# Mixture-of-experts FFN: the second weight chunk moves from plain tiles to seven-product pairs, and the work around the seam is put in another order

### What does this kernel compute?

```python
# 1: a shared expert and the two chosen of 8, by softmax of router_logits (cond_8)
rw = softmax(router_logits); w, sel = top_k(rw, 2); w = w / w.sum(-1)
def gemma_mlp(x, gate_w, up_w, down_w):
    return (gelu_tanh(x @ gate_w) * (x @ up_w)) @ down_w
c = sum_k w[b, k] * gemma_mlp(x, skill[sel[b, k]]) + gemma_mlp(x, shared)
# 2: one expert for each batch, chosen by the last token
logits = gelu(c[:, -1] @ Wp1 + bp1) @ Wp2 + bp2
s = argmax(softmax(logits))
r = gelu(c @ W1[s] + b1[s]) @ W2[s] + b2[s]
out = x + (c + 0.3 * (r @ Wo + bo))
```

### Which lines change?

HEAD falls from 2 to 1, so the head has four tiles instead of eight and there are two pairs more (46). The roundings, sums and remainders for the first pair's chunk, now chunk 1, are spread over tiles 1 to 3, each behind that tile's GELU. In the first pair the copies of its partial sums and its two sums come ahead of the last head tile's h rounding and h remainder, and of the split of the chunk's d. The softmax of the experts moves ahead of the first weights on VectorE; picking the experts (choose) follows in the third pair. The work beside the pairs is renumbered by two.

```diff
@@ -51,7 +51,7 @@
     MIX = 0.3
     QB = 32
     GROUPS = P // QB
-    HEAD = 2
+    HEAD = 1
     assert B == 2 and KH == 2 and H == CW and HALF == 512 and CHUNKS == 4 and B * E <= P
 
 
@@ -519,7 +519,7 @@
 
             def beside(n):
 
-                k = n - 9
+                k = n - 11
                 if k in (0, 2, 4, 6):
                     x1_hi(k)
                     x1_hi(k + 1)
@@ -578,6 +578,8 @@
                 A = turn[:, BANK_A[n % 2], :]
                 if before:
                     h_round(*before, 1)
+                else:
+                    sc.wait_ge(gelu_done, len(HEAD_TILES))
                 sc.wait_ge(m_done[1], n + 1)
                 sc.activation(turn[:, BANK_B, :], A, ACT.Copy).then_inc(a_seeded, 1)
                 sc.wait_ge(m_done[5], n + 1)
@@ -586,6 +588,9 @@
                 sc.activation(e_kept, turn[:, BANK_D, :], ACT.Copy).then_inc(e_saved, 1)
                 if before:
                     h_round(*before, 0)
+                else:
+                    h_round(0, 0, *HEAD_TILES[-1])
+                    hi(chunk_no(b, j, i // 2), "d")
                 sc.wait_ge(m_done[6], n + 1)
                 if n:
                     sc.wait_ge(gate1_done, n)
@@ -608,8 +613,8 @@
             last.then_inc(route_exp, 1)
             load_table(ACT.Gelu_apprx_tanh, 4)
 
+            sc.sem_inc(hi_done["g"], 1)
             x_hi(1)
-            sc.sem_inc(hi_done["g"], 1)
             hi(0, "u")
             x_hi(0)
             sc.wait_ge(x_split, KH)
@@ -617,14 +622,20 @@
             hi(0, "d")
             for n, (i, t) in enumerate(HEAD_TILES):
                 tile_gelu(i, t)
+                if n == 1:
+                    hi(1, "g")
+                elif n == 2:
+                    xs_hi(0)
+                    hi(1, "rs")
                 if n < 3:
-                    hi(1, ("g", "u", "d")[n])
-                if n >= 4:
-                    xs_hi(n - 4)
-                    hi(2, ("g", "rs", "nr", "u1")[n - 4])
-                    if n == 7:
-                        hi(2, "d")
-                h_round(0, 0, i, t)
+                    h_round(0, 0, i, t)
+                if n == 2:
+                    xs_hi(1)
+                    hi(1, "nr")
+                elif n == 3:
+                    xs_hi(2)
+                    hi(1, "u1")
+                    xs_hi(3)
             before = None
             for unit in PAIRS:
                 pair(*unit, before)
@@ -807,7 +818,9 @@
 
             def beside(n):
 
-                k = n - 2
+                if n == 2:
+                    choose()
+                k = n - 4
                 if k in (0, 1, 3, 5):
                     x1_turn((0, 1, None, 2, None, 3)[k])
                 elif k in (2, 4, 6, 7):
@@ -837,12 +850,13 @@
                 if before:
                     up0_product(*before)
                     h_rest(*before, 1)
-                prepare(C, i % 2, 0)
+                    prepare(C, i % 2, 0)
                 if n == SWITCH + 1:
                     take_moe(0, 1)
                 if before:
                     h_rest(*before, 0)
-                prepare(C, i % 2, 1)
+                if before:
+                    prepare(C, i % 2, 1)
                 beside(n)
                 ve.wait_ge(m_done[7], n + 1)
                 ve.wait_ge(e_saved, n + 1)
@@ -852,6 +866,11 @@
                 if n:
                     ve.wait_ge(gelu_done, gelu_no[b, j, i, 0])
                 ve.tensor_tensor(gate1, turn[:, BANK_D, :], b_kept, ALU.add).then_inc(gate1_done, 1)
+                if before is None:
+                    h_rest(0, 0, *HEAD_TILES[-1])
+                    prepare(C, i % 2, 0)
+                    lo(C - 1, "d")
+                    prepare(C, i % 2, 1)
                 prepare(C, i % 2, 2)
                 if n == LOGITS:
                     router_logits(0, turn[0:1, BANK_A[(n + 1) % 2], 0:E])
@@ -939,6 +958,8 @@
                 ve.wait_ge(route_dve, B + 4)
                 for b in range(B):
                     ve.max(top[:, b, :], prob[:, b, :]).then_inc(route_dve, 1)
+
+            def choose():
                 ve.wait_ge(route_dve, 2 * B + 4)
                 for b in range(B):
                     ve.max_index(top_i[:, b, :], top[:, b, :], prob[:, b, :]).then_inc(route_dve, 1)
@@ -962,6 +983,7 @@
             ve.wait_ge(route_dve, B)
             ve.tensor_scalar(neg[:, :], top[:, :, 0], -1.0, None, ALU.mult).then_inc(route_neg, 1)
             ve.memset(gain[:, :], 1.0).then_inc(route_dve, 1)
+            route()
 
             ve.wait_ge(w_loaded[0][0], 16)
             ve.tensor_copy(split_part(w_hi, 0, "g"), raw_part(0, "g")).then_inc(first_hi_done, 1)
@@ -973,33 +995,28 @@
             lo(0, "d")
             x_sums(0)
             x_sums(1)
-            ve.wait_ge(route_dve, B + 1)
             for n, (i, t) in enumerate(HEAD_TILES):
                 tile_product(i, t)
                 if n == 0:
                     x_sums(2)
                     x_sums(3)
-                elif n < 4:
-                    lo(1, ("g", "u", "d")[n - 1])
-                elif n == 4:
-                    w_sums(2, 0)
-                elif n == 5:
-                    w_sums(2, 1)
-                    w_sums(2, 2)
-                elif n == 6:
-                    lo(2, "rs")
-                elif n == 7:
-                    lo(2, "nr")
-                if n >= 4:
-                    xs_lo(n - 4)
-                h_rest(0, 0, i, t)
-                if n == 3:
-                    route()
-                elif n == 4:
-                    lo(2, "g")
-                elif n == 7:
-                    lo(2, "u1")
-                    lo(2, "d")
+                elif n == 1:
+                    w_sums(1, 0)
+                elif n == 2:
+                    w_sums(1, 1)
+                    w_sums(1, 2)
+                    xs_lo(0)
+                    lo(1, "rs")
+                if n < 3:
+                    h_rest(0, 0, i, t)
+                if n == 2:
+                    lo(1, "g")
+                    xs_lo(1)
+                    lo(1, "nr")
+                elif n == 3:
+                    xs_lo(2)
+                    lo(1, "u1")
+                    xs_lo(3)
             before = None
             for unit in PAIRS:
                 pair(*unit, before)
```

### Where does the old version spend its time?

The page is one execution under the profiler, slowest core; times in us unless marked ns, Lnnn a source line. Parts: engine busy times, 40 slices in busy tenths (PEclk is TensorE's granted clock), DMA queues, the critical chain, the costliest instruction groups (busy, mean ns, idle before and its releaser), DMA issues.

```text
span 432.5 us, 6496 instructions
## 1 busy us (share of the span) xinstructions
PE 426.4 (99%) x2008; PEld 354.4 (82%) x2008; DVE 358.8 (83%) x614; ACT 296.9 (69%) x530; POOL 11.6 (3%) x22
## 2 busy tenths in 40 slices
PE   7999999999999999999999999999999999999997
PEld 4888888888888888888888787888888888889897
DVE  4977889989998999879889888989899885668963
ACT  5556777676878777777777978688787866574350
POOL 3700000000000000000000000000000000000000
PEclk8999999999999999999999999999999999999999
DMA  7510761202211121112112021621211000014202
GB/s 248 155 49 24 146 195 48 75 26 57 66 50 48 49 75 43 54 50 66 34 49 74 30 60 58 124 86 49 73 39 36 3 0 0 2 48 87 75 0 99
DMA packets 43361, 27.57 MB, mean 64 GB/s; under 512 B 19808, under 2 KB 42592, under 8 KB 43328
## 3 DMA queue, kind: packets, MB, share of 16 engines
q1 hardware_dynamic: 42528, 26.36, 21.7%
q0 software_dynamic: 512, 0.66, 0.6%
q10 hardware_dynamic: 288, 0.14, 0.1%
HBM read 25.05 MB, written 2.10 MB: 63 GB/s over the span
## 4 chain that ended last, share of the span: by engine, by line
PE 96%; DMA 1%; ACT 1%; SPq 0%; issue 0%; DVE 0%; ACTq 0%
PE turn L1082 64%; PE acc L1082 31%; DMA xo<-in_x_dram 1%; PE acc L1225 1%; ACT L518 1%; PE acc L1267 0%; ACT turn L582 0%; ACT h_hi L573 0%; SPq L332 0%; SPq L338 0%; DVE xo L1027 0%; ACT rexp L515 0%; PE acc L1182 0%; PE turn L1182 0%; ACT nav L511 0%
## 5 line engine op out<-in xcount | busy, mean ns | idle before, releaser
L1082 PE MATMUL turn<-xT_hi,w_lo 128*128 128x512 f32 (+1 forms) x372 | 142.7, 384 | 0.2 <-ACT turn L582 0.2
L1082 PE MATMUL turn<-xT_lo,w_hi 128*128 128x512 f32 (+1 forms) x372 | 141.9, 381 | 0.0
L1082 PE MATMUL turn<-xT_hi,w_hi 128*128 128x512 f32 (+1 forms) x372 | 141.6, 381 | 0.0
L573 ACT ACTIVATE h_hi<-h 128x512 fp32r<-128x512 f32 x96 | 60.3, 628 | 44.7 <-DVE h L790 44.6
L800 DVE TENSOR_TENSOR h_lo<-h,h_hi 128x512 fp32r<-128x512 f32 x96 | 67.5, 704 | 19.2 <-ACT h_hi L573 17.4
L1082 PEld LDWEIGHTS turn<-xT_hi,w_lo 128*128 128x128 f32 x372 | 70.3, 189 | 15.0 <-ACT turn L582 1.4
L1082 PEld LDWEIGHTS turn<-xT_hi,w_hi 128*128 128x128 f32 x372 | 70.2, 189 | 13.5
L1082 PEld LDWEIGHTS turn<-xT_lo,w_hi 128*128 128x128 f32 x372 | 70.3, 189 | 12.9
L1082 PE MATMUL acc<-h_hi,w_lo 128*128 128x512 f32 x192 | 75.0, 390 | 0.0
L1082 PE MATMUL acc<-h_hi,w_hi 128*128 128x512 f32 x192 | 74.7, 389 | 0.0
L1082 PE MATMUL acc<-h_lo,w_hi 128*128 128x512 f32 x192 | 74.7, 389 | 0.0
(11 more groups left out here) (146 smaller groups left out, 458.5 us busy)
## 6 DMA issues: line engine op xcount, KB each, us to landing
w_raw<-n_L_cond_skill_gate_dram SPq DMA_DIRECT2D x16, 256.0 KB, 3.0
w_raw<-in_L_cond_skill_up_dram SPq DMA_DIRECT2D x16, 256.0 KB, 2.9
w_raw<-n_L_cond_skill_down_dram SPq DMA_DIRECT2D x16, 256.0 KB, 2.8
xo<-in_x_dram SPq DMA_DIRECT2D x4, 512.0 KB, 5.5
w_raw<-_L_cond_shared_gate_dram SPq DMA_DIRECT2D x8, 256.0 KB, 3.4
w_raw<-in_L_cond_shared_up_dram SPq DMA_DIRECT2D x8, 256.0 KB, 3.1
w_raw<-_L_cond_shared_down_dram SPq DMA_DIRECT2D x8, 256.0 KB, 2.8
out_dram<-xo SPq DMA_DIRECT2D x7, 256.0 KB, 2.1
```

The costliest lines, as they stand in the source:

```text
L573: sc.activation(h_hi[:, m % RING, :], h32[:, m % 2, :], ACT.Copy).then_inc(h_hi_done, 1)
L1082: ins = pe.matmul(o, l, r, start=start and i == 0, stop=stop and i == len(passes) - 1, skip_group_check=True)
```

### What were the times without the change?

| | |
|---|---|
| three runs | 434.1, 436.83, 436.67 us (median 436.67) |
| profiled execution, own time | 434.44 us |
| its span | 432.5 us |
| TensorE matmul busy | 426.4 us (99%) |
| VectorE busy | 358.8 us (83%) |
| ScalarE busy | 296.9 us (69%) |
| chain that ended last | TensorE 96%, DMA 1%, ScalarE 1% |
| granted clock, mean | 0.996 |

### What was predicted before the run?

TensorE was taken to set the time where the change acts. From 436.67 us, less 1.36 for six matmuls, plus 0.7 of new waits, came 436.0 us; predicted 435.9 us, range 433.2 to 437.9.

### What happened to the run time?

Slower: a run takes 0.82% more time than it did.

The changed kernel takes 439.97 us (median of 6 runs, 437.92 to 440.79); the kernel before takes 436.37 us beside it. The ratio is 1.0082, with a 95% interval of 1.0059 to 1.0106: 0.8% slower, 3.6 us, where 0.2% faster was forecast. The profiled execution after took 437.92 us, the fastest of the six, and its span is 436.1 us; the one before took 434.44 us with a span of 432.5 us.

What follows compares the result with a forecast made beforehand.

Steps and rivals of the forecast that it cites:

- 0.7 us of new waits: First two pairs: TensorE waits newly for operands VectorE prepares late, 0.7 us in all, added to the time.
- The saving: Second weight chunk run as pairs, 21 matmuls instead of 24 for each of two i: 6 x 0.227 = 1.36 us.
- The seam itself: Four head tiles to first pair: pair starts near 22.9 us, VectorE's preparation ends after 26.4, operands arrive about when needed.
- The slack of 5.5 us: Head before the change: VectorE waits for TensorE, 5.4 us ahead of the products of h, counted as 5.5 us of slack.
- the delay at up1: Second pair: VectorE still carries about a microsecond of delay, its 0.69 us sum for up1 standing behind the late roundings.
- the way to a slower end: First two pairs: VectorE two or three microseconds late, TensorE at half rate, 441.3 us; slower by over 1%: 0.06.
- Later pairs run as before: Pairs after the first two: run as before the change, so no gain or loss is counted there.

### Why was the prediction wrong?

The forecast was 435.9 us, 0.2% faster than the kernel before: six matmuls saved by running the second weight chunk as pairs, less 0.7 us of new waits. Measured were 439.97 us against 436.37, 0.8% slower.

- **The saving is real.** Six matmuls fewer at 0.227 us were to give 1.36 us. From the clearing of the accumulators behind the third tile to that of the second batch, the kernel before takes 183.42 us. With the next chunk's weight sums put back ahead of up1 (the sum on VectorE that completes a pair's up) the changed kernel takes 183.56 us. Longer steps behind that clearing lose 0.23 us in the first and 1.68 us in the second, counted beyond 0.227 us each; without them 183.19 and 181.88 us are left, 1.3 us apart, and the page counts 2002 matmuls where there were 2008.

- **The seam itself was read rightly, but with less slack than it counted.** The forecast had VectorE's preparation for the first pair end after 26.4 us, each operand about when TensorE asks. It ended at 26.0 us (25.30 + 0.68), the first pair started at 22.69 us, and no step in it was above 0.3 us. The slack of 5.5 us that it counted was VectorE's idle time before eight products, from 5 to 44 us. Only 1.6 us of it lie up to the fourth tile's product; the rest lies in the four tiles that the change takes out. The four tiles are programmed the same in the edited versions of the changed kernel. In three of their four profiles (next chunk's sums put back, experts picked in the first pair, TensorE's long wait filled with matmuls of zeros) TensorE waited 0.75, 0.84 and 0.45 us at the start of the first pair for VectorE's remainder of the gate weights, which costs 0.7 to 1.1 us with the slower steps around it. So that the changed kernel's profile shows no gap here is in part luck: the seam alone can cost the 0.7 us that were counted for two pairs.

- **The step that failed: "I count 0.7 us of new waits in the first two pairs".** The waits of the first two pairs cost 4.4 us, at one place: 2.94 us in which TensorE waited in the second pair for ScalarE's copy of the first partial sum, and 1.43 us of slow steps behind it. The forecast summed VectorE's work and compared it with the time, and looked for the delay at up1. It didn't follow what the change does inside the first pair: the sums of the next chunk were moved behind up1, gate1 and the last head tile's remainder, while ScalarE's list still has the roundings of these sums ahead of the pair's second GELU.

- **The main cause of the slower time is this order.** VectorE idles 1.77 us before up1, then makes the sums at 29.64 to 31.72 us; ScalarE waits 3.6 us for them, and behind their roundings stands a GELU whose operand is ready at 29.13 and which starts at 32.61 us; its product, rounding and the copy follow one by one, and TensorE stands until 35.26 us. With only the sums put back ahead of up1, in the idle time, the ratio to the kernel before falls from 1.0082 to 0.9987: about 4.1 us, more than the whole loss of 3.6. VectorE's load is the same in both, so this loss is not the load of the shorter head; in the trace with the sums put back the waits of the first two pairs come to 1.6 us, where the changed kernel lost 4.4. With only ScalarE's GELU moved ahead of the roundings the ratio is 1.0040, and TensorE still waits 1.72 us, because the product of that GELU on VectorE then stands behind the sums.

- **The slow clock is a third of the loss at that place.** The forecast named, as the way to a slower end, a late VectorE, an idle TensorE and the half rate: 4 us of waits, 2 us of slow matmuls, 441.3 us, and gave a slowdown of over 1% only 6 chances in 100. The trace has that course at a smaller size, 2.94 and 1.43 us. The steps of 0.43 us are twice the usual 0.227, the 1.2 GHz level. With the wait filled by matmuls of zeros the steps behind it are 0.34 and then 0.23 us and the ratio falls to 1.0047, about 1.5 us less. The Trainium skill ("TensorE: Matmul & The Clock Gate", Part 1) says that the throttled state is the default and that activity releases it; the filled wait, with steps of 0.23 us in place of 0.43, agrees.

- **"Later pairs run as before" missed a second, small wait.** The pick of the experts moved into the third pair, and the loads of the second batch's x, which follow it, went from 43.43 to 50.00 us. VectorE waited 1.2 us for them and TensorE lost 0.5 us near 66.5. With the pick put in the first pair that gap was gone from the trace; it also shrank to 0.06 us with the pick left late and the weight sums put back, so it needs both the late pick and the long wait before it. The time didn't show it (ratio 1.0094, 1.0063 to 1.0125), so its share of the measured time stays open.

- **The sum by the two traces:** -1.36 (matmuls), -0.24 (the third tile ends earlier, with fewer slow steps in the first tile), +4.37 (second pair), +0.52 (near 66.5), -0.23 (a gap of before at 41 us that went) make +3.06 us; up to the second batch's clearing the traces differ by 3.28 us, so 0.2 us are unassigned, and at the end by 3.6. The last 0.4 us are steps of 0.50 and 0.31 us at 407.56, where the change edits nothing. At the same place the profile with ScalarE's GELU moved ahead has 1.13 and 0.31 us, and that with the sums put back has no step above 0.24; what makes them stays open.

### What carries over to other kernels?

When work is moved back on one engine, look up where its consumer stands in the other engine's list: everything behind that consumer moves too, even work whose operands are ready. A sum of an engine's work against the time available shows whether an order exists that fits; only following each list, wait by wait, through the first two rounds after the seam shows whether this order is it. A new wait of TensorE is priced with the slow matmuls behind it.

### What was not expected of the hardware?

- TensorE's clock fell after an idle stretch of 2.78 us (changed kernel, granted clock 0.74 from 36 to 40 us) and one of 2.79 us (experts picked in the first pair, 0.59), and did not after one of 1.72 us (second GELU moved ahead, steps of 0.34 and 0.24 us). With the experts picked in the first pair the slow steps began only about 1.1 us after TensorE had resumed at 34.99. These are single profiles.
- The first tile began at half rate in the profiles of the kernel before, the changed kernel and the one with TensorE's wait filled (granted clock from 8 to 12 us 0.57, 0.65 and 0.57), and ran at the full rate in those with the sums put back and with the experts picked in the first pair (1.00). With the GELU moved ahead the granted clock from 8 to 12 us reads 1.00 too, but the first steps are 0.57 and 0.43 us; there the steps show the rate and the granted clock does not. The program up to the first tile is the same in all of these but the kernel before, so one profile's first 12 us can be about 1.3 us apart from another's without any edit. In the two with the full rate TensorE then waited 0.75 and 0.84 us for VectorE's remainder of g in the first pair, and when it came to the long wait of the second pair it was only 0.3 to 0.4 us ahead, so most of the lead was lost again.
